# Projecting the attention heads of two steps into one PSUM bank, with one add for both

### What is the reference?

```python
x = _layernorm(x + _L1_attn_ref(x, ...), axis=-1)
x = _layernorm(x + _L1_xattn_ref(x, ctx_2048, ...), axis=-1)

def _L1_attn_ref(x, Wq, bq, Wk, bk, Wv, bv, Wo, bo, key_weights):
    ...
    qg = q.reshape(B, NUM_KV, GROUP, S, HEAD_DIM)
    scores = jnp.einsum('bkgsd,bktd->bkgst', qg, k) * SCALE
    ...
    a = jax.nn.softmax(scores, axis=-1)
    o = jnp.einsum('bkgst,bktd->bkgsd', a, v)
    o = o.reshape(B, NUM_HEADS, S, HEAD_DIM).transpose(0, 2, 1, 3).reshape(B, S, NUM_HEADS * HEAD_DIM)
    return o @ Wo.T + bo
```

### Which lines change?

The projections of an even step and of the odd one behind it accumulate in one bank: four matmuls in a row, at the odd step's place in the list. At an even step nothing is projected or added. One add per pair takes the bank into `H`. The waits count pairs. `oT1` gets a fourth buffer, so two other tiles of the same store move 256 columns further. Each sequence has eight steps, so no pair crosses two sequences.

```diff
--- before.py
+++ after.py
@@ -283,7 +283,7 @@
         q_parts = as_bf16(early[:, 0:2 * HX * DX]).rearrange("p (h c) -> p h c", h=HX)
         qT_t = as_bf16(early[:, 512:512 + 2 * N]).rearrange("p (r h t) -> p r h t", r=2, h=HX)
         q_rows = early[:, 512 + 2 * N:512 + 2 * N + D].rearrange("p (h c) -> p h c", h=HX)
-        oT1 = early[:, 768 + 2 * N:768 + 2 * N + 6 * P].rearrange("p (r n) -> p r n", r=3)
+        oT1 = early[:, 768 + 2 * N:768 + 2 * N + 8 * P].rearrange("p (r n) -> p r n", r=4)
         am = sb("am", [P, 2 * HX])
         scl = sb("scl", [P, 2 * HX])
         inv = sb("inv", [P, 2 * HX])
@@ -296,8 +296,8 @@
         sv = sb("sv", [P, KD])
         rv = sb("rv", [P, KD])
         PAIRED = NB // 2
-        rT_t = early[:, 3584:3584 + N].bitcast(F16).rearrange("p (r c i t) -> p r c i t", r=2, c=PAIRED, i=2)
-        c_t = early[:, 3584 + N:3584 + N + N // 2].bitcast(U8).rearrange("p (r n) -> p r n", r=2)
+        rT_t = early[:, 3840:3840 + N].bitcast(F16).rearrange("p (r c i t) -> p r c i t", r=2, c=PAIRED, i=2)
+        c_t = early[:, 3840 + N:3840 + N + N // 2].bitcast(U8).rearrange("p (r n) -> p r n", r=2)
 
 
         I2 = 512
@@ -555,6 +555,9 @@
         def y_bank(s):
             return 2 if s < E_BEHIND - 4 else B_ROWS
 
+        def last_of_pair(s):
+            return s % 2 == 1
+
         def steps_in_order():
 
             done = {}
@@ -644,12 +647,16 @@
                 ins.then_inc(o_full, 1)
 
             def project(s):
-                hh = s % KV
+
+                if not last_of_pair(s):
+                    return
+                hh = s % KV - 1
                 pe.wait_ge(values_copied, s + 1)
-                claim(y_bank(s), y_read, s + 1)
-                for j in range(2):
-                    ins = pe.matmul(psum[:, y_bank(s), 0:D], oT1[:, s % 3, j * P:j * P + P], WoT1[:, 2 * hh + j, :],
-                                    start=(j == 0), stop=(j == 1))
+                claim(y_bank(s), y_read, s // 2 + 1)
+                for n in range(2):
+                    for j in range(2):
+                        ins = pe.matmul(psum[:, y_bank(s), 0:D], oT1[:, (s - 1 + n) % 4, j * P:j * P + P], WoT1[:, 2 * (hh + n) + j, :],
+                                        start=(n == j == 0), stop=(n == j == 1))
                 ins.then_inc(y_full, 1)
 
             def turn_x(b):
@@ -773,9 +780,9 @@
 
             def copy_values(s):
                 act.wait_ge(o_full, s + 1)
-                if s >= 3:
-                    act.wait_ge(y_full, s - 2)
-                act.activation(oT1[:, s % 3, :], psum[:, values_bank(s), 0:2 * P], ACT.Copy).then_inc(values_copied, 1)
+                if s >= 4:
+                    act.wait_ge(y_full, s // 2 - 1)
+                act.activation(oT1[:, s % 4, :], psum[:, values_bank(s), 0:2 * P], ACT.Copy).then_inc(values_copied, 1)
 
             def copy_x(b):
                 act.wait_ge(x_turned, b + 1)
@@ -883,10 +890,13 @@
                 dve.reciprocal(rd_t[:, s % 2, :], d_t[:, s % 2, :]).then_inc(recip_ready, 1)
 
             def add_projected(s):
-                b, hh = s // KV, s % KV
-                dve.wait_ge(y_full, s + 1)
+
+                if not last_of_pair(s):
+                    return
+                b, hh = s // KV, s % KV - 1
+                dve.wait_ge(y_full, s // 2 + 1)
                 if hh:
-                    dve.wait_ge(y_read, s)
+                    dve.wait_ge(y_read, s // 2)
                 else:
                     dve.wait_ge(xb_ready, 2 * NCH + b // 2 + 1)
                 dve.tensor_tensor(H[:, b, :], psum[:, y_bank(s), 0:D], H[:, b, :] if hh else XB[:, b, :], ALU.add).then_inc(y_read, 1)
@@ -899,7 +909,7 @@
             per_dim = lambda v: v.unsqueeze(2).to_broadcast([P, HX, DX])
 
             def tile_stats(b):
-                dve.wait_ge(y_read, KV * (b + 1))
+                dve.wait_ge(y_read, KV // 2 * (b + 1))
                 dve.bn_stats(st[:, b, :], H[:, b, :]).then_inc(query_step, 1)
 
             def tile_moments(b):
@@ -1959,7 +1969,7 @@
             sp.dma_start(b_qkv, W["b_qkv"]).then_inc(s_w["w_qkv"], 16)
             sp.dma_start(WoT1, W["WoT1"]).then_inc(s_w["WoT1"], 16)
 
-            sp.wait_ge(y_full, C_STEPS)
+            sp.wait_ge(y_full, C_STEPS // 2)
             sp.dma_start(W_gu, W["w_gu"]).then_inc(s_w["w_gu"], 16)
             sp.dma_start(W_dn, W["w_dn"]).then_inc(s_w["w_dn"], 16)
```

### What did one profiled run look like?

The page is one execution under the profiler, slowest core; times in us unless marked ns, Lnnn a source line. Parts: engine busy times, 40 slices in busy tenths (PEclk is TensorE's granted clock), DMA queues, the critical chain, the costliest instruction groups (busy, mean ns, idle before and its releaser), DMA issues.

```text
span 983.1 us, 17674 instructions
## 1 busy us (share of the span) xinstructions
PE 852.5 (87%) x5718; PEld 560.0 (57%) x5719; DVE 638.3 (65%) x1774; ACT 526.9 (54%) x1287; POOL 313.5 (32%) x478
## 2 busy tenths in 40 slices
PE   7888899999969988898888988889876558999996
PEld 3775775666746655555555555555543327446665
DVE  1644636455456679988889889898987764622225
ACT  2313113222256678897888978889886772122220
POOL 2312100000567745444454444544531001200004
PEclk9879979999989999999999999999995557899998
DMA  9100000113400000000000000000008301011112
GB/s 355 65 1 1 1 1 1 43 43 125 209 1 1 1 2 1 2 2 1 2 1 2 2 1 2 1 2 2 1 2 362 152 22 44 27 43 43 43 49 91
DMA packets 14846, 42.94 MB, mean 44 GB/s; under 512 B 2608, under 2 KB 9776, under 8 KB 13616
## 3 DMA queue, kind: packets, MB, share of 16 engines
q1 hardware_dynamic: 13440, 38.22, 10.3%
q0 software_dynamic: 768, 2.10, 0.7%
q10 hardware_dynamic: 560, 1.64, 0.5%
HBM read 35.92 MB, written 6.03 MB: 43 GB/s over the span
## 4 chain that ended last, share of the span: by engine, by line
PE 54%; ACT 17%; DVE 15%; issue 11%; POOL 2%; DMA 1%; DVEq 0%; ACTq 0%; POOLq 0%; SPq 0%
PE psum L1362 19%; ACT probs_zone L755 7%; PE psum L1184 5%; ACT early L800 5%; PE psum L626 4%; ACT early L807 4%; PE psum L1139 3%; PE psum L685 3%; PE psum L634 3%; PE psum L1194 3%; DVE early L967 2%; PE psum L651 2%; PE psum L436 1%; DVE probs_zone L871 1%; PE psum L609 1%
## 5 line engine op out<-in xcount | busy, mean ns | idle before, releaser
L961 DVE TENSOR_REDUCE mx_t<-psum 128x1 f32<-128x1024 f32 x128 | 156.1, 1220 | 33.7 <-PE psum L685 32.4
L800 ACT ACTIVATE early<-psum,nb_t,sq_all 128x1024 uint8<-128x1024 f32 x128 | 153.9, 1203 | 2.1 <-POOL nb_t L1058 1.7
L755 ACT ACTIVATE probs_zone<-probs_zone,region 128x128 f32<-128x128 f32 x256 | 99.2, 391 | 10.6 <-DVE region L877 10.6
L609 PE MATMUL psum<-region,XT 128*128 128x384 f32 x256 | 98.9, 510 | 1.2 <-DVE region L852 1.2
L1058 POOL TENSOR_SCALAR nb_t<-mx_t,nsq_all 128x1 f32<-128x1 f32 x128 | 33.9, 265 | 193.5 <-DVE mx_t L961 190.5
L685 PE MATMUL psum<-kspT,early 64*128 64x512 bf16 x256 | 56.2, 429 | 44.8 <-DVE early L967 28.1
L967 DVE CAST early<-psum 128x512 f16<-128x512 uint8 x128 | 87.1, 681 | 2.3 <-PE psum L693 2.2
L807 ACT ACTIVATE early<-psum 128x512 f16<-128x512 uint8 x128 | 75.2, 587 | 20.2 <-PE psum L693 20.2
L1362 PE MATMUL psum<-early,region 128*128 128x256 f32 (+4 forms) x464 | 76.5, 356 | 5.0 <-DVE region L1773 3.4
L1362 PE MATMUL psum<-XT,early 128*128 128x512 f32 (+1 forms) x152 | 71.8, 631 | 6.2 <-DMA XT<-in_xT 5.3
L1362 PEld LDWEIGHTS psum<-early,region 128*128 128x128 f32 (+3 forms) x464 | 66.0, 197 | 16.8 <-issue 6.1
(11 more groups left out here) (255 smaller groups left out, 1648.0 us busy)
## 6 DMA issues: line engine op xcount, KB each, us to landing
early<-in_fc SPq DMA_DIRECT2D x16, 256.0 KB, 2.8
region<-in_w_dn SPq DMA_DIRECT2D x1, 4096.0 KB, 32.7
region<-in_w_qkv SPq DMA_DIRECT2D x1, 3072.0 KB, 11.7
region<-in_WoT SPq DMA_DIRECT2D x1, 2048.0 KB, 19.4
early<-x_slots SPq DMA_DIRECT2D x16, 128.0 KB, 2.2
x_slots<-H SPq DMA_DIRECT2D x1, 1920.0 KB, 19.4
y_slots<-early SPq DMA_DIRECT2D x15, 128.0 KB, 1.7
region<-in_b_qkv SPq DMA_DIRECT2D x1, 1536.0 KB, 14.9
```

The source lines that it names most:

```text
L609: ins = pe.matmul(psum[:, B_ROWS, 0:QKV], XT[:, k, b * P:b * P + P], w_qkv[:, h, k, :], start=(k == 0), stop=(k == KD - 1))
L755: act.activation(sl, sl, ACT.Exp, bias=m_t[:, s % 2, g:g + 1], accum_out=d_t[:, s % 2, g:g + 1]).then_inc(exps_done, 1)
L800: act.activation(c_t[:, g % 2, :], scores_at(g), ACT.Exp, bias=nb_t[:, g % 2:g % 2 + 1], scale=sq_all[:, b, h:h + 1], accum_out=sums_t[:, ...
L961: dve.tensor_reduce(mx_t[:, g % 2:g % 2 + 1], scores_at(g), AX, ALU.max).then_inc(maxed, 1)
```

### How fast was the old version?

| what | before |
|---|---|
| median of 3 runs | 985.23 us (982.79 to 989.76) |
| the profiled execution, its own time | 984.91 us |
| its span | 983.1 us |
| PE busy | 852.5 us (87%) |
| DVE busy | 638.3 us (65%) |
| ACT busy | 526.9 us (54%) |
| POOL busy | 313.5 us (32%) |
| stretch 560 to 620 us: PE, DVE, ACT, POOL busy | 52.89, 53.95, 50.30, 28.65 us |
| the same stretch: granted TensorE clock | 0.97 |
| the adds of L892 | 64, from 298 to 741 us |

### What did the forecast say?

From 380 to 740 us no engine is full; a loop between ScalarE and TensorE sets the time. Terms +10, +3, -4 and -3 us sum to about +6 us: 991 us, 980 to 999 in 8 of 10.

### What happened to the run time?

The kernel now needs 3.3% more time.

The change made the kernel slower: 1017.62 us in the median (1015.98 to 1019.28, 4 runs) against 987.12 us (982.79 to 989.76, 4 runs). The ratio of the runs is 1.0333, with a 95% interval of 1.0295 to 1.0372; the two medians by themselves give 1.031. The profiled execution has a span of 1014.9 us, 31.8 us more than before.

The account below looks back on a forecast made before the run.

Parts of the forecast that it names:

- the burst delays the second score matmul: Odd iterations, 380 to 740 us: projection ends 0.88 us later against 0.47 us slack, so the loop grows by 0.4 us.
- +10 us: Cost of the longer projection ahead of the second score matmul, over 26 odd iterations among 52 merged iterations that project.
- +3 us for the iterations that stall for X: Six or seven odd iterations stall first for the copy of X, 1.7 us at most, leaving no slack: +3 us.
- the longer wait in an even iteration is free: Even iterations: TensorE waits longer for the same ScalarE unpack and gains little; no cost was set for this wait.
- -4 us and -3 us given back: -4 us: even iterations where TensorE, not ScalarE, came last; -3 us: first 15 steps, where adds that waited for projections drop.
- the adds buy nothing: Removing 32 adds, 12.5 us of VectorE, mostly buys nothing in the shared stretch; VectorE idled 0.40 us behind such an add.
- The rival that VectorE paces the even iterations: VectorE paces most even iterations, adds come back in full: 975 us; chance of faster by over 1%: 0.08.
- the fourth buffer frees no wait: The fourth buffer of `oT1` frees no wait that the profile rows show; no size given.

### Why was the prediction wrong?

**The main cause.** The prediction was 991 us (980 to 999), the time was 1017.62 us. The loss has two main parts, both from bunching the projections. First, leaving out the even step's matmuls lets TensorE idle 1.3 us where it idled 0.5 us, and the granted clock then falls to half more often. With two throwaway matmuls put into each of these places, the clock stayed at 1.00 through all steps of the profiled execution and the kernel took 993.18 us: 24.4 us less than the change, with more work. The mean granted clock was 0.896 to 0.900 in the runs of the change and 0.923 to 0.931 in those with the throwaway matmuls. With the idle places kept and half the projection work left out, so without a burst, the kernel still took 990.96 us against 983.85 us. Second, the burst itself costs time at full clock, as the kernel with the throwaway matmuls shows: 3.6 us in the first 15 steps (77.0 against 73.4 us) and about 9 us in steps 15 to 63.

**The sum of the measured loss**, from the traces: 12.6 us of burst at full clock; 8.5 us for the clock in steps 15 to 63; 4.7 us for it in the first 15 steps (81.7 against 77.0 us); 3.9 us behind the steps; 2.1 us ahead of the stage, not from the change. Of the 4.7 us about 2.6 us are not from the change either: in the profiled execution of the change the clock was low ahead of the first projection, and a kernel with all matmuls in place lost the same 2.6 us there. The cause of the 3.9 us stays open: they vanished with the throwaway matmuls (266.6 us in place of 270.5 us), but the kernel with the idle places and without the burst did not have them either (266.2 us). The 8.5 us are 14.2 us (381.0 against 366.8 us) less the 5.7 us that the kernel before lost to its own four falls there (its steps at the stall for X took 9.11, 9.00, 8.90 and 9.04 us where the clock fell and 7.70 us where it did not, and the next steps 0.5 us more in all).

**Right: the burst delays the second score matmul.** In an iteration that projects an odd step, TensorE's second score matmul stands right behind the projection, and in the kernel before it waited 0.47 us for ScalarE's unpack. The prediction set four more passes (0.88 us) against this slack, +10 us, and +3 us for the iterations that stall for X. Read at full clock, an iteration that projects an odd step grew by 0.33 us in two of four cases, by 0.87 us with the stall and by nothing in the fourth: 1.5 us per sequence, 9 us over six of them. The mechanism of this term was right, and its size, 13 us in all against 9 us measured in steps 15 to 63, too large.

**Wrong: that the longer wait in an even iteration is free.** An iteration of an even step projects nothing after the change. The prediction said that "in an even one TensorE waits longer for the same unpack and gains little". The wait came as described, 1.32 us. It was priced only as a missing gain, and it cost 8.5 us by the clock in steps 15 to 63 and about 2 us more in the first 15. The trace of before already had the sign: its clock fell at 450, 511, 573 and 634 us, each time behind TensorE's 1.7 us stall for the copy of X. The change adds 23 idle places of 1.3 us, and of the eight stretches of low clock in its steps 15 to 63 four begin behind one of them, three behind the stall for X, and one behind neither. The range had no room for a term that was not in the sum.

**Wrong: -4 us and -3 us given back.** The prediction took 4 us off for even iterations in which TensorE came last, and 3 us for adds that fall out of the first 15 steps. Even iterations gave back nothing (6.61 against 6.62 us), and the first 15 steps became 3.6 us longer at full clock in place of 3 us shorter.

**Right: the adds buy nothing.** The prediction said so for most of them, as VectorE stood idle right behind such an add. With 32 adds left out and the matmuls in place, the kernel took 984.16 us, a ratio of 0.9996 (0.9979 to 1.0013). VectorE worked 7.4 us less in steps 15 to 63 and its head maxima waited 6.5 us longer for the score matmul (17.5 against 11.0 us). The rival that VectorE paces the even iterations, with 975 us, is refuted by this run. That the fourth buffer frees no wait was right too: with it alone the kernel took 986.0 us.

The Trainium skill, page "TensorE: Matmul & The Clock Gate", section "A second HAM failure mode: psum-queue depth-cycling", tells of a kernel in which short idle times between groups of matmuls let the clock swing between its two levels and cost throughput between the bursts. This trace agrees: idle times of 1.3 us, a granted clock of 0.96 over 381.0 us, and 1.00 once they were filled.

### What carries over to other kernels?

Before work of TensorE is bunched, look not only at what the burst delays but at the idle time left where the work was, and at what the granted clock did behind such idle times in the trace you have. Work that fills a wait is not free to remove: here it held the clock. An instruction taken off an engine that waits right behind it can be worth nothing, however busy the engine looks: leaving out 32 of the 64 adds took 7.4 us off VectorE's work in steps 15 to 63 and nothing off the kernel's time.

### What did the runs show of the hardware?

- Idle times of 1.3 us went ahead of falls of the granted clock from 1.00 to 0.50, as the one of 1.34 us at 489.7 us.
- A single idle time does not decide it. In steps 15 to 63 of the change TensorE stood idle 23 times for 1.3 us and six times for 1.7 us, and the clock fell eight times. The kernel before fell at four of its six stalls of 1.7 us for the copy of X; the kernel with the throwaway matmuls has the same six stalls, and in its profiled execution the clock fell at none. It has more matmul work per iteration and TensorE waits less for the unpack (10.6 us in 23 times from 380 to 740 us, against 13.7 us in 29 times before). That this held the clock at the six stalls is likely and not shown: its runs differ in the mean granted clock (0.923 to 0.931), and the trace is of one of them.
- Low clock costs less than half its length in this loop. By windows of 2 us the change has 34 us at half clock in steps 15 to 63 (0.96 over 381.0 us gives some 30 us), for 14.2 us lost; the four falls of the kernel before cost 5.7 us. VectorE and ScalarE did not slow down with it: they were busy 318.05 and 307.75 us there, and 317.54 and 307.07 us in the kernel whose clock stayed at 1.00.
